# Two-layer graph kernel: chunks of nodes pass sums, norm and table in one run; loads of four blocks, constants and gates in PSUM

**Profile.** How to read it: one execution, slowest core, us unless ns; L and a number is a source line. 1 busy time by engine, 2 the same in 40 slices (tenths; PEclk the granted TensorE clock), 3 DMA queues, 4 the chain that set the end, 5 groups by cost and what they waited for, 6 DMA issues and landing times.

```text
span 6112.5 us, 119624 instructions
## 1 busy us (share of the span) xinstructions
PE 4250.4 (70%) x24710; PEld 2731.1 (45%) x24710; DVE 4707.9 (77%) x10140; ACT 2574.2 (42%) x6155; POOL 3665.9 (60%) x3698
## 2 busy tenths in 40 slices
PE   6215999999999999999999996233443444443334
PEld 4213555555555555555555553233333333333334
DVE  9888888898888988889888897655555555555554
ACT  5103777777777777777777774000000000000000
POOL 1003656666666666666566653577777777777774
PEclk9657999999999999999999998555555555555555
DMA  6502333333333333333333333222222222222222
GB/s 246 136 0 55 79 79 80 79 78 78 79 79 79 78 78 79 80 80 79 78 78 79 81 78 79 56 52 52 52 53 52 53 52 53 53 53 53 52 53 61
DMA packets 492085, 442.70 MB, mean 72 GB/s; under 512 B 276353, under 2 KB 372994, under 8 KB 490882
## 3 DMA queue, kind: packets, MB, share of 16 engines
q0 software_dynamic: 122816, 174.24, 16.6%
q1 hardware_dynamic: 334818, 246.43, 14.1%
q10 hardware_dynamic: 34400, 21.45, 1.6%
HBM read 363.85 MB, written 77.85 MB: 72 GB/s over the span
## 4 chain that ended last, share of the span: by engine, by line
PE 43%; POOL 16%; DVE 14%; issue 14%; DMA 7%; ACT 3%; SPq 1%; POOLq 0%; DVEq 0%; ACTq 0%
PE ps_hidden L1630 9%; POOL ends L787 8%; PE ps_beta L1682 8%; POOL work L787 8%; PE ps_hidden L1631 7%; PE ps_beta L1690 7%; DVE work L1335 6%; PE ps_alpha L1664 4%; DVE work L1210 3%; PE ps_sum L1701 3%; ACT beta_scaled L883 3%; PE ps_T L1619 3%; DMA attn<-in_edge_weight 3%; DMA ends<-src_table,gather_sb 2%; DMA work<-src_table,src_sb 2%
## 5 line engine op out<-in xcount | busy, mean ns | idle before, releaser
L689 POOL DMA_INDIRECT ends<-split_table,src_sb x808 | 776.1, 961 | 1232.3 <-issue 1225.8
L1210 DVE TENSOR_TENSOR work<-work,ps_hidden 128x512 f32<-128x512 f32 x1616 | 1103.9, 683 | 26.2 <-ACT work L831 6.6
L1630 PE MATMUL ps_hidden<-ends_parts,w_high 128*128 128x512 f32 x2424 | 1066.7, 440 | 62.8 <-DVE work L1210 61.0
L787 POOL DMA_INDIRECT work<-src_table,src_sb x808 | 826.4, 1023 | 336.9 <-issue 233.8
L787 POOL DMA_INDIRECT ends<-src_table,gather_sb x808 | 865.2, 1071 | 246.2 <-issue 233.7
L689 POOL DMA_INDIRECT ends<-split_table,gather_sb x808 | 806.3, 998 | 331.0 <-issue 256.4
L831 ACT ACTIVATE work<-ps_hidden 128x512 f32<-128x512 f32 x1616 | 963.4, 603 | 63.7 <-PE ps_hidden L1631 34.5
L1631 PE MATMUL ps_hidden<-ends_hot,window 128*128 128x512 f32 x2424 | 954.9, 394 | 0.0
L1033 ACT ACTIVATE gates<-dots 128x8 f32<-128x8 f32 x404 | 84.3, 209 | 2016.6 <-DVE dots L1527 2016.6
L1854 PE MATMUL ps_beta<-work,equal 128*128 128x128 f32 x1616 | 417.1, 440 | 720.7 <-DVE work L1554 720.7
L1854 PE MATMUL ps_beta<-work,dst_rows_sb 128*128 128x128 f32 x1616 | 418.4, 440 | 693.5 <-DVE work L1554 693.5
(11 more groups left out here) (199 smaller groups left out, 7029.5 us busy)
## 6 DMA issues: line engine op xcount, KB each, us to landing
window<-window_table SPq DMA_DIRECT2D x808, 96.2 KB
dst_rows_sb<-by_src SPq DMA_DIRECT2D x404, 128.0 KB
ends<-in_edge_attr SPq DMA_DIRECT2D x202, 128.0 KB
key_rows<-in_edge_attr SPq DMA_DIRECT2D x202, 128.0 KB
window_table<-parts SPq DMA_DIRECT2D x49, 386.0 KB, 2.4
sums<-key_rows POOLq DMA_DIRECT2D x404, 32.6 KB
ends<-split_table,src_sb POOLq DMA_INDIRECT x808
ends<-split_table,gather_sb POOLq DMA_INDIRECT x808
```

Of the source, the lines that this page charges most:

```text
L689: pool.indirect_dma_start(out=ends[m][:, t, :], out_offset=None, in_=split_table, in_offset=bass.IndirectOffsetOnAxis(ap=src_windows[m][:, ...
L787: pool.indirect_dma_start(out=ends1_windows[m][:, t, :], out_offset=None, in_=src_table, in_offset=bass.IndirectOffsetOnAxis(ap=src_window ...
L1210: nc.vector.tensor_tensor(hidden[k][:, :], scaled[k % NL][:, :], ps_hidden[k % NL][:, :], ALU.max).then_inc(hidden_ready, 1)
L1630: nc.tensor.matmul(o, w1_high[:, k * P:(k + 1) * P], ends_parts[j][:, :], start=True, stop=False)
```

**Timings so far.**

| what | value |
| --- | --- |
| median of 3 runs | 6118.24 us (6115.89 to 6122.27) |
| the profiled execution, its own time | 6114.35 us |
| its span in the profile | 6112.5 us |
| TensorE matmul busy | 4250.4 us (70%) |
| VectorE busy | 4707.9 us (77%) |
| ScalarE busy | 2574.2 us (42%) |
| GpSimd busy | 3665.9 us (60%) |
| 1100 to 3690 us (layer 0) | PE 2540, DVE 2328, ACT 1884, POOL 1572 us busy |
| 3880 to 6060 us (layer 1) | PE 875, DVE 1247, ACT 112, POOL 1681 us busy |

**Task.**

```python
# between the layers and around them
h = relu(layernorm(x));  x = x + layer0(h)
h = relu(layernorm(x));  x = x + layer1(h)

# layer0, per edge (row = src, col = dst), 4 heads
e      = concat(h[row], h[col])
alpha  = lrelu(w2 . lrelu(gate_w1 e));  a = pos[col] * exp(alpha)
beta   = lrelu(msg_w2 lrelu(msg_w1 e))
out    = mean over heads of  segsum(a * beta, row) * (1 / segsum(a, row) + 1e-16)

# layer1, per edge
pa = sigmoid(feat . prob_w);  ra = sigmoid(feat . score_w)
m  = (h[src] * pa + (feat @ review_w.T) * (ra * weight)) * cj[src]
out = segsum(m, dst) * ci
```

**Patch.** Between the layers a loop over chunks interleaves, on VectorE, the weighting, the two halving adds over the heads, the add to x with its row sum, variance and scale of the chunk before, and the table of the chunk before that; ScalarE takes squares (with the sum accumulated), the root, and the normalisation with its rectifier. Each chunk of the table is stored by its own DMA. In layer 1 the three loads per block become three loads per four blocks, double-buffered, the first two sets of them issued early in layer 0. `columns`, the two dot weights, the gates and the product of gate and weight lie in PSUM and not in SBUF. In layer 0 the two window loads of a block become one, and the index loads serve two blocks each.

```diff
+        attn_quads = [sb(f"attn_quads{j}", [P, 4, T]) for j in range(2)]
+        src_quads = [sb(f"src_quads{j}", [P, 4, T], I32) for j in range(2)]
+        columns_ps = ps_T[:, 0:WIN]
+        dots_w_ps = ps_T[:, WIN:WIN + 2 * D].rearrange("p (a d) -> p a d", a=2)
+        gates_ps = ps_alpha[:, 0:2 * T].rearrange("p (a t) -> p a t", a=2)
+        feat_gate_ps = ps_sum[:, 0:T]
...
 # sync: layer 0
-                for a in range(2):
-                    at = D + a * WIN0
-                    sp.dma_start(window[j][at:at + WIN0, :].bitcast(F32),
-                                 window_table[bass.ds(first, WIN0), a, :]).then_inc(window_in[j], 16)
+                sp.dma_start(window[j][D:P, :].bitcast(F32),
+                             window_table[bass.ds(first, WIN0)].rearrange("n a w -> (n a) w")).then_inc(window_in[j], 16)
...
 # sync: layer 1
+            def load1_quad(quad, odd):
+                b = 4 * quad
+                sp.dma_start(src_quads[odd][:, :, :],
+                             src[bass.ds(b, 4)].rearrange("b p t -> p b t")).then_inc(edge_in1w[odd], 16)
+                sp.dma_start(feat_quads[odd].rearrange("p b t d -> p b (t d)"),
+                             edge_attr[bass.ds(b, 4)].rearrange("b p t d -> p b (t d)")).then_inc(edge_in1w[odd], 16)
+                sp.dma_start(attn_quads[odd][:, :, :],
+                             edge_weight[bass.ds(b, 4)].rearrange("b p t -> p b t")).then_inc(edge_in1w[odd], 16)
...
+            for c in range(NCH):
+                sp.wait_ge(table_ready, c + 1)
+                sp.dma_start(nodes(src_table)[:, c * CH:(c + 1) * CH, :],
+                             table_sb[:, c * CH:(c + 1) * CH, :]).then_inc(src_tabled, 16)
...
+            def load1_windows(b, quad, half, m, odd):
+                if m == 0 and not first_quads(quad):
+                    sp.wait_ge(terms1_step, 16 * (quad - 1))
                     settle(sp)
+                    load1_quad(quad, odd)
...
 # scalar: between the layers
+            def norm_chunk(c):
+                act.wait_ge(shift_ready, c + 1)
+                for t in range(c * CH, (c + 1) * CH):
+                    nc.scalar.activation(centered[:, t, :], x_sb[:, t, :], ACT.Relu, bias=shift[:, t:t + 1],
+                                         scale=stat[:, 3, t:t + 1]).then_inc(normed, 1)
+            def square_chunk(c):
+                act.wait_ge(x_summed, 2 * c + 2)
+                for t in range(c * CH, (c + 1) * CH):
+                    nc.scalar.activation(squares[:, t, :], x_sb[:, t, :], ACT.Square, bias=stat[:, 0, t:t + 1], scale=-float(D),
+                                         accum_out=stat[:, 1, t:t + 1]).then_inc(squared, 1)
+            for c in range(NCH + 1):
+                if c >= 1:
+                    root_chunk(c - 1)
+                if c < NCH:
+                    square_chunk(c)
+                if c >= 1:
+                    norm_chunk(c - 1)
...
 # vector: between the layers
+            def weigh_chunk(c):
...
+                nc.vector.tensor_tensor(q[:, 1, :, 0:H * D].rearrange("p t (h d) -> p t h d", h=H),
+                                        q[:, 0, :, 0:H * D].rearrange("p t (h d) -> p t h d", h=H),
+                                        inverse[:, :, :].unsqueeze(3).broadcast_to([P, CH, H, D]), ALU.mult).then_inc(part_free, 1)
+            def add_chunk(c):
...
+                mid(nc.vector.tensor_tensor(q[:, 1, :, 0:2 * D], q[:, 1, :, 0:2 * D], q[:, 1, :, 2 * D:4 * D], ALU.add))
+                mid(nc.vector.tensor_tensor(q[:, 1, :, 0:D], q[:, 1, :, 0:D], q[:, 1, :, D:2 * D], ALU.add))
+                nc.vector.tensor_tensor(x_chunk, x_chunk, q[:, 1, :, 0:D], ALU.add).then_inc(x_summed, 1)
...
+            for c in range(NCH + 2):
+                if 1 <= c <= NCH:
+                    variance(c - 1)
+                if c < NCH:
+                    weigh_chunk(c)
+                if 1 <= c <= NCH:
+                    shift_chunk(c - 1)
+                if c < NCH:
+                    add_chunk(c)
+                if c >= 2:
+                    table_chunk(c - 2)
...
 # vector: layer 1
-                    nc.vector.tensor_tensor(products[:, a, :, :], feat_windows[m][:, :, :],
-                                            dots_w[:, a, :].unsqueeze(1).broadcast_to([P, T, D]),
+                    nc.vector.tensor_tensor(products[:, a, :, :], feat_quads[odd][:, m, :, :],
+                                            dots_w_ps[:, a, :].unsqueeze(1).broadcast_to([P, T, D]),
                                             ALU.mult).then_inc(dot_step, 1)
...
-                nc.vector.tensor_tensor(hot_four[m], columns[:, :].unsqueeze(1).broadcast_to([P, T, WIN]),
+                nc.vector.tensor_tensor(hot_four[m], columns_ps.unsqueeze(1).broadcast_to([P, T, WIN]),
                                         offset[:, bass.ds(b * T, T)].unsqueeze(2).broadcast_to([P, T, WIN]),
                                         ALU.is_equal).then_inc(hot_ready, 1)
...
                 nc.vector.tensor_tensor(terms1_windows[m][:, :, 0:D], ends1_windows[m][:, :, 0:D],
-                                        gates[:, 0, :].unsqueeze(2).broadcast_to([P, T, D]), ALU.mult).then_inc(terms1_step, 1)
+                                        gates_ps[:, 0, :].unsqueeze(2).broadcast_to([P, T, D]), ALU.mult).then_inc(terms1_step, 1)
```

More of the change, by code:

```diff
@@ L102, in gnn @@
         parts = [sb(f"parts{j}", [P, T, CH, W0]) for j in range(2)]
-        squares = parts[0][:, :, :, :].rearrange("p a t w -> p (a t w)")[:, 0:NT * D].rearrange("p (t d) -> p t d", d=D)
+        first_squares = parts[0][:, :, :, :].rearrange("p a t w -> p (a t w)")[:, 0:NT * D].rearrange("p (t d) -> p t d", d=D)
         zeros = parts[1][:, :, :, :].rearrange("p a t w -> p (a t w)")[:, 0:ZW]
@@ L196, in gnn @@
         ends1_windows = ends1 + [ends[j][:, :, 0:D + 1] for j in range(2)]
-        feat_windows = feat + [key_rows[j][:, 0:2, :].rearrange("p t e -> p (t e)").bitcast(F32)
-                               .rearrange("p (t d) -> p t d", d=D) for j in range(2)]
+        feat_at = 2 * CH * W0
+        feat_quads = [parts_flat[0][:, feat_at + j * 4 * T * D:feat_at + (j + 1) * 4 * T * D]
+                      .rearrange("p (b t d) -> p b t d", b=4, d=D) for j in range(2)]
         terms1_windows = [hidden[m][:, :].rearrange("p (t w) -> p t w", w=W1) for m in range(4)]
-        attn_windows = attn + [sb(f"attn{j}", [P, T]) for j in range(2, 4)]
+        attn_quads = [sb(f"attn_quads{j}", [P, 4, T]) for j in range(2)]
+        src_quads = [sb(f"src_quads{j}", [P, 4, T], I32) for j in range(2)]
         src_windows = src_sb + gather_sb
+        src_pairs = [sb(f"src_pairs{a}", [P, 2 * T], I32) for a in range(2)]
         hot_four = [equal[j][:, :, :].bitcast(F32) for j in range(2)] + [dst_rows_sb[j][:, :, :].bitcast(F32) for j in range(2)]
@@ L209, in gnn @@
         empty = sb("empty", [P, CH])
+        shift = sb("shift", [P, NT])
+        squares = work[:, 0:NT * D].rearrange("p (t d) -> p t d", d=D)
         mean = beta_scaled[:, 0:CH * D].rearrange("p (t d) -> p t d", d=D)
@@ L254, in gnn @@
         part_free = sem("part_free")
+        mid_step = sem("mid_step")
+        part_weighed = sem("part_weighed")
+        x_summed = sem("x_summed")
+        squared = sem("squared")
+        var_ready = sem("var_ready")
+        rooted = sem("rooted")
+        shift_ready = sem("shift_ready")
+        normed = sem("normed")
+        table_ready = sem("table_ready")
         edge_in1 = [sem(f"edge_in1_{j}") for j in range(2)]
@@ L305, in gnn @@
         window_copied = sem("window_copied")
-        edge_in1w = [sem(f"edge_in1w{m}") for m in range(4)]
+        edge_in1w = [sem(f"edge_in1w{j}") for j in range(2)]
         gathered1w = [sem(f"gathered1w{m}") for m in range(4)]
         window_added = sem("window_added")
+        constants_ready = sem("constants_ready")
         carry_ready = sem("carry_ready")
@@ L328, in gnn @@
         index_first = sem("index_first")
-        index_in = [sem(f"index_in{m}") for m in range(4)]
+        index_in = [sem(f"index_in{a}") for a in range(2)]
         gathered0 = [sem(f"gathered0_{m}") for m in range(4)]
@@ L370, in quads @@
                 for m in range(4):
-                    body(4 * quad + m, quad, m, quad % 2)
+                    body(4 * quad + m, quad, quad // 2, m, quad % 2)
             with eng.Fori(1, (NQ - 3) // 2) as i:
@@ L374, in quads, with first_quads @@
                     for m in range(4):
-                        body(8 * i + 8 - 4 * odd + m, 2 * i + 2 - odd, m, odd)
+                        body(8 * i + 8 - 4 * odd + m, 2 * i + 2 - odd, i + 1 - odd, m, odd)
             for quad in range(NQ - 2, NQ):
                 for m in range(4):
-                    body(4 * quad + m, quad, m, quad % 2)
+                    body(4 * quad + m, quad, quad // 2, m, quad % 2)
         def early(b):
             return isinstance(b, int) and b < 2
+        def first_quads(quad):
```

(123 more changed lines are left out.)

30 lines of the change are left out of this document (11 added, 19 removed).

**Forecast.** The prediction took GpSimd's issue of gathers to bound layer 1. From 6118 us it subtracted 150 us for shorter gathers and 14 us between the layers, giving 5954 us, with 5915 to 6005 us for eight cases in ten.

**After the run.** New time over old: 0.9685, so faster.

The changed kernel takes 5924.4 us (median of 8 runs, 5922.6 to 5925.9) against 6117.6 us (8 runs, 6112.9 to 6122.3): 193 us less, a ratio of 0.9685 with a 95% interval of 0.9675 to 0.9696. The profiled execution took 5924.9 us, its span is 5923.2 us.

The account below looks back on a forecast made before the run.

Parts of the forecast that it names:

- What bounds layer 1: Layer 1: GpSimd's issue of gathers sets the pace, four gathers of 1.05 us with 0.30 us gaps, 5.4 us a block.
- The size of the delay: Layer 1: with operands in PSUM a gather takes 0.95 to 0.96 us, 5.03 us a block, 150 us less in all.
- Which instruction: Layer 1: a gather that begins while VectorE compares two SBUF operands takes 1.28 us.
- The loads of four blocks: Layer 1: the quad loads remove a few GpSimd waits for an edge load and change little else.
- Between the layers: Stage between the layers, where GpSimd rests 91 us: about 14 us less, not 30, as VectorE's chunk grows and waits for ScalarE.
- Layer 0: Layer 0: held by TensorE, VectorE and ScalarE; one window DMA in place of two leaves it alone.
- The way to a slower kernel: Layer 1: any VectorE work delays gathers and quad loads come late, 2 us per quad, 6306 us; chance of slower 0.03.

**Why the prediction was right.**

The measured 5924.4 us lies inside the range of 5915 to 6005 us, 30 us below the forecast of 5954 us; the kernel became 193 us faster, from 6117.6 us.

The main cause: GpSimd's issue of gathers bounds layer 1, and a gather that begins while VectorE works on two SBUF tensors is held up until VectorE's instruction has ended. With one of the two in PSUM it isn't. The kernel before with only the four small operands of VectorE moved to PSUM (the row of column numbers, the two dot weights, the gates, the product of gate and weight) took 5950.1 us against 6116.8 us, 167 us less, and its 1616 gathers of layer 1 went from 1023 and 1071 ns to 944 and 943 ns. The changed kernel with only those operands back in SBUF took 6068.6 us, 144 us more than 5924.4 us.

- **What bounds layer 1.** The prediction took it to be four gathers and their gaps, 5.4 us a block. Right: 404 blocks went from 2183.7 to 2017.3 us, 4.99 us a block, and the busy time of the gathers fell by the same 166 us; every gap between two of them stayed at 0.30 us.
- **The size of the delay.** The prediction took 0.95 to 0.96 us for a gather afterwards, 5.03 us a block and 150 us in all, because it read the mean of the layer-0 gathers (961 and 998 ns) as the best to be had beside a busy VectorE. It is 0.944 us, 4.99 us a block, 166 us. This is the larger of the two mis-sized terms. Most of what the layer-0 mean has above 0.944 us is no such delay: 396 of its 1616 gathers come right behind a sums add and take 1.05 us, the others 0.955 us on average. The shortest duration in layer 1 itself (0.94 us) was the better bound.
- **Which instruction.** It held that a comparison of two SBUF operands delays a gather. Right: with the columns alone back in SBUF the kernel took 6016.9 us, 92.5 us more. The products with the dot weights and the gated terms hold up gathers too, by 0.08 and 0.10 us on average.
- **The loads of four blocks.** It expected little of one set of loads for four blocks. Right: with the same loads cut into twelve the kernel took 5925.2 us. The few waits for a load that it thought they would remove were not there: in the kernel before, too, every gap between two gathers of layer 1 was 0.30 us.
- **Between the layers.** It expected 14 us less, not 30 us, because VectorE's chunk would grow and wait for ScalarE's squares. GpSimd's wait for the table fell from 91.0 to 76.9 us, 14.1 us; VectorE does stand about 2 us in each chunk for the squares, so the chunks take 8.7 us in place of 7.7 us, and what follows them 12 us in place of 30 us. The prediction shows no sum for its 14 us, so that the number came out to 0.1 us is luck; its direction and its reason were right. No run took this stage apart: the waits are read from the trace.
- **Layer 0.** It held that layer 0 would stay as it was. Wrong by 9 us: it became about 0.1 us shorter in each of its 101 groups of four blocks. Neither the merged window load nor the index loads for two blocks account for it (5925.4 and 5924.9 us with one or the other undone); what does was not found.
- **The way to a slower kernel.** It was that any work of VectorE would delay the gathers, PSUM or not, and that GpSimd would wait 2 us for each set of loads for four blocks. Neither occurred: gathers that began while VectorE read an operand from PSUM took 0.944 us, and no gap between two gathers of layer 1 was over 0.32 us. The 2 us stood on no row of the trace.

The terms add up: 150 forecast and 166 measured, 14 and 14, 0 and 9, which makes 189 us in the two profiled executions, where 164 were forecast. The rest up to 193 us is the profiled execution of the kernel before, which was 3 us under the median.

**What to carry to other kernels.**

Where GpSimd's indirect DMAs set the pace, sort them by what VectorE does at the moment they begin. If those that meet an instruction with two SBUF inputs are longer than the rest, put the small operand of each such instruction (a constant row, a gate) in a free part of PSUM. Begin with the longest instruction, since a gather is held to its end, and take the shortest gather of the same loop, not the mean of another loop, as the duration that is left.

**What the runs showed of the hardware.**

- A GpSimd gather that began inside a VectorE instruction with two SBUF inputs ended 0.81 to 0.85 us after that instruction's end, in all 728 cases of layer 1 of the kernel before that took over 0.98 us. The other way round VectorE lost at most 0.08 us: products with the dot weights that began inside a running gather took their 0.42 us.
- The delay follows the number of SBUF inputs, not SBUF traffic: a reduce that reads 128x256 from SBUF and writes to SBUF left the gathers at 0.94 us, a product of two SBUF tensors of the same size took them to 1.02 us.
- VectorE paid next to nothing for reading PSUM: the 128x512 comparison took 681 ns from SBUF and 680 ns with the columns in PSUM. The exception is the small 128x128 comparison of one tensor with a scalar, 283 ns from SBUF and 340 ns from PSUM.
- ScalarE's seven squares of 128x64, each with its accumulator read, take 2.4 us, 0.33 us a piece; the accumulator reads show as instructions of their own of 0.19 us.
